# Copying the mixed values of an attention stage out of the accumulator on ScalarE instead of VectorE

## What was changed

The copy `out` leaves VectorE's program and enters ScalarE's. VectorE had it at the head of each unit's step, for the unit four before; ScalarE has it at the head of its step, ahead of the split of the keys, also for the unit four before. Its operands, its waits and its count stay. At the end of the stage the last four copies are put between and behind ScalarE's last two copies of probabilities.

```diff
@@ ScalarE
+                def out(it, j):
+
+                    u, n, h = it * UNITS + j, j // HK, j % HK
+                    act.wait_ge(pv_done, u + 1)
+                    if h == 0:
+
+                        wait(act, o_st[n], it * 16)
+                    at = (6 + j % 2) * BANK + P
+                    nc.scalar.activation(o[n][:, h, :], ps[:, at:at + P], ACT.Copy).then_inc(o_done, 1)
+
                 def body(it, first, last):
                     for j in range(UNITS):
                         u, b = it * UNITS + j, j % 2
+                        if j >= OUT_LAG:
+                            out(it, j - OUT_LAG)
+                        elif not first:
+                            out(it - 1, j - OUT_LAG + UNITS)
                         ahead(split_k, it, j, K_AHEAD, last)
                         if j >= 2:
                             copy_out(it, j - 2)
@@
                 pairs(act, body, last=True)
+                for j in range(UNITS - OUT_LAG, UNITS - 2):
+                    out(PAIRS - 1, j)
                 for j in range(UNITS - 2, UNITS):
                     copy_out(PAIRS - 1, j)
+                for j in range(UNITS - 2, UNITS):
+                    out(PAIRS - 1, j)
 
             @block.vector
             def _(dve):
-                def out(it, j):
-
-                    u, n, h = it * UNITS + j, j // HK, j % HK
-                    dve.wait_ge(pv_done, u + 1)
-                    if h == 0:
-
-                        wait(dve, o_st[n], it * 16)
-                    at = (6 + j % 2) * BANK + P
-                    nc.vector.tensor_copy(o[n][:, h, :], ps[:, at:at + P]).then_inc(o_done, 1)
-
@@
-                        if at(OUT_LAG):
-                            out(*at(OUT_LAG))
                         ahead(rest_k, it, j, K_REST, last)
@@
                 norm(PAIRS - 1, UNITS - 1)
-                for j in range(UNITS - OUT_LAG, UNITS):
-                    out(PAIRS - 1, j)
```

## The program it belongs to

```python
q, k = rope(rmsnorm(x @ Wq.T)), rope(rmsnorm(x @ Wk.T)); v = x @ Wv.T
k_all = concat([k_cache[block_table], k]);  v_all = concat([v_cache[block_table], v])
scores = einsum('bqhd,bkhd->bhqk', q, k_all) * SCALE       # keys past the cached length are masked
probs  = softmax(scores)
o      = einsum('bhqk,bkhd->bqhd', probs, v_all)
x = x + o @ Wo.T
x = x + mlp_with_adapters(x);  x = x + adapter(x);  x = x + linear_with_adapter(x)
```

## The kernel as it stood

| what | value |
|---|---|
| median of 3 runs | 1525.52 us (1525.24 to 1526.2) |
| the profiled execution's own time | 1526.0 us |
| its span in the trace | 1524.2 us |
| TensorE matmul busy, whole span | 1454.4 us (95%) |
| VectorE busy | 1029.0 us (68%) |
| ScalarE busy | 909.7 us (60%) |
| GpSimd busy | 721.1 us (47%) |
| mean granted TensorE clock | 0.988 of full speed |

### One profiled run, no edit

How to read it: one execution, slowest core, us unless ns; L and a number is a source line. 1 busy time by engine, 2 the same in 40 slices (tenths; PEclk the granted TensorE clock), 3 DMA queues, 4 the chain that set the end, 5 groups by cost and what they waited for, 6 DMA issues and landing times. The chain is left out here.

```text
span 1524.2 us, 31472 instructions
## 1 busy us (share of the span) xinstructions
PE 1454.4 (95%) x9132; PEld 1292.2 (85%) x9132; DVE 1029.0 (68%) x2333; ACT 909.7 (60%) x2158; POOL 721.1 (47%) x1009
## 2 busy tenths in 40 slices
PE   5999999969999999999999999989999999999998
PEld 3878888848999999999999999977777788778886
DVE  8989999408999999989999998843322323243324
ACT  5878888617888888878888887742320322123221
POOL 6656565437778777777778777410000022000100
PEclk8999999988999999999999999999999999999999
DMA  5224242585888988888888888675210433432311
GB/s 160 84 84 164 84 161 115 153 271 172 286 284 288 289 284 278 274 260 274 285 284 287 290 285 261 253 287 207 86 79 1 152 113 111 142 115 70 97 55 50
DMA packets 191453, 284.80 MB, mean 187 GB/s; under 512 B 15649, under 2 KB 151073, under 8 KB 185378
## 3 DMA queue, kind: packets, MB, share of 16 engines
q1 hardware_dynamic: 163490, 184.15, 36.8%
q0 software_dynamic: 27904, 99.90, 19.0%
HBM read 239.95 MB, written 44.04 MB: 186 GB/s over the span
## 5 line engine op out<-in xcount | busy, mean ns | idle before, releaser
L839 PE MATMUL ps<-probs_t,v_pages 128*128 128x128 f32 x2048 | 271.4, 276 | 2.0 <-DMA v_pages<-in_v_rows,v_rows_now 2.0
L890 ACT ACTIVATE probs<-probs,low 128x544 f32<-128x544 f32 x256 | 192.1, 750 | 114.9 <-DVE low L934 112.5
L839 PEld LDWEIGHTS ps<-probs_t,v_pages 128*128 128x128 f32 x2048 | 249.0, 192 | 5.8 <-DMA v_pages<-in_v_rows,v_rows_now 2.3
L927 DVE TENSOR_TENSOR k_lo<-k_pages,k_hi 128x576 fp32r<-128x576 f32 x256 | 198.0, 774 | 57.3 <-ACT k_hi L867 57.3
L114 PE MATMUL ps<-k_hi,q_lo 128*128 128x272 f32 x512 | 171.7, 335 | 26.3 <-DVE k_lo L927 17.5
L934 DVE CUSTOM_DVE_ANT_0 probs<-ps,mask 128x544 f32<-128x544 f32 x256 | 182.9, 715 | 0.0
L921 DVE TENSOR_SCALAR probs<-probs,inv 128x544 f32<-128x544 f32 x256 | 150.4, 588 | 37.8 <-PE ps L116 4.0
L114 PE MATMUL ps<-w_qkv_hi,x_lo 128*128 128x512 f32 x384 | 161.3, 420 | 14.1 <-POOL w_qkv_lo L597 8.6
L867 ACT ACTIVATE k_hi<-k_pages 128x576 fp32r<-128x576 f32 x256 | 170.6, 667 | 5.7 <-PEq L294 5.7
L215 POOL DMA_INDIRECT v_pages<-in_v_rows,v_rows_now x128 | 130.9, 1023 | 58.5 <-issue 32.2
L202 POOL DMA_INDIRECT k_pages<-in_k_pages,k_rows_now x128 | 130.6, 1020 | 55.1 <-issue 29.2
(11 more groups left out here) (135 smaller groups left out, 3246.3 us busy)
## 6 DMA issues: line engine op xcount, KB each, us to landing
k_pages<-in_k_pages SPq DMA_DIRECT2D x384, 128.0 KB
q_scratch<-k_pages SPq DMA_DIRECT2D x8, 2048.0 KB, 7.3
q<-q_scratch SPq DMA_DIRECT2D x32, 512.0 KB
o_scratch<-o_t SPq DMA_DIRECT2D x32, 512.0 KB
o_in<-o_scratch SPq DMA_DIRECT2D x16, 1024.0 KB, 8.9
w_qkv<-in_w_qkv SPq DMA_DIRECT2D x11, 1024.0 KB, 8.9
w_gu<-in_w_gu SPq DMA_DIRECT2D x22, 512.0 KB, 3.9
k_pages<-k_scratch SPq DMA_DIRECT2D x64, 128.0 KB
```

Source lines behind the costliest of these rows:

```text
L839: nc.tensor.matmul(dst, vg[n][:, c, h * D:h * D + D], pt[b][:, c, :], start=(c == 0), stop=False)
L890: nc.scalar.activation(p[:, :], p[:, :], ACT.Exp, bias=low[b][:, 0:1], scale=-1.0, accum_out=tot[b][:, :]).then_inc(exp_done, 1)
L927: nc.vector.tensor_tensor(k_lo[j % RING][:, :, :], kg[n][:, :, h, :], k_hi[j % RING][:, :, :], ALU.subtract)\
```

## Measured

Run time went up by 1.6%.

| what | before | after |
|---|---|---|
| median | 1525.86 us (1525.24 to 1526.34, 4 runs) | 1549.87 us (1549.05 to 1554.76, 4 runs) |
| ratio | 1 | 1.0164, 95% interval 1.0143 to 1.0186 |
| profiled execution, its span | 1526.0 us, 1524.2 us | 1549.35 us, 1547.5 us |

The account below looks back on a forecast made before the run. The prediction took TensorE to bound the attention stage, with VectorE close behind. ScalarE overflow of 9 us plus 2 us for the late copy minus 4 us of VectorE relief gave +7 us: 1532 us, range 1516 to 1552.

Parts of the forecast that it names:

- What bounds the stage: Attention stage, 400 to 600 us: TensorE bounds it, busy 197.27 of 200 us, with VectorE close behind at 186.78.
- ScalarE's gaps would overflow, 9 us: ScalarE ahead of the exponential: 0.25 us copies overflow idle gaps averaging 0.45 us by 0.035 us each, 9 us in all.
- The late copy holds up the transpose of the new keys, 2 us: TensorE's transpose of new keys: the copy ends 0.6 us after it was ready, leaving about 0.2 us margin; cost 2 us.
- VectorE's relief gains 4 us: VectorE in the attention stage: losing 256 copies, 72.7 us of busy time, gains only 4 us on the path.
- Slower, 1532 us: Whole kernel: +7 us, to 1532 us; slower given chance 0.50, same 0.23, faster 0.27.

## Review

### Why the direction was right and the reasons were not

The main cause: GpSimd sets the pace of the attention stage, in the kernel before and after, and the change lengthened GpSimd's chain without touching its program. With the copy gone from VectorE's step, VectorE's key subtraction follows the minimum directly and starts 0.2 us sooner in the step. The two engines then fall into a rhythm in which more of GpSimd's instructions begin inside that subtraction and take longer for it. The same GpSimd instructions took 549.8 us instead of 522.8, and the span grew by 23.3 us. The growth lies on that subtraction: between 400 and 950 us the GpSimd instructions that began during it, or less than 0.02 us ahead of it, ran longer than the shortest of their kind by 37.1 us before and 60.5 us after (0.06 us and less not counted); those that began during VectorE's scaling and mask, by 28.7 and 26.4 us. With a copy from the accumulator put back into VectorE's step, and the real copy left on ScalarE, it was 36.9 us, and the kernel took 0.9983 of the time before (0.9959 to 1.0006): the copy missing from VectorE's step was the cost, not the copy's new engine. With zeros written to SBUF in its place the subtraction began as late in the step as before the change, and the kernel took 1.0274 of the time before: the place has to be one in which GpSimd can run.

- **What bounds the stage.** The prediction said TensorE, by its 197.27 us of 200. This step failed. TensorE was nearly full, but once in each sequence it waited for GpSimd's low part of the queries, and started 0.06 to 0.08 us after it each time. GpSimd looked free because its busy share, 158.57 of 200, leaves out the 0.81 us after each index copy and the 0.30 us ahead of each further gather. Between 400 and 900 us of the trace before these came to 87.5 us, 35 in 200; the 20.5 us ahead of the 256 low parts over some 620 us add 6.6 in 200. Together that is 200. With a part of GpSimd's work taken out, the usual sequence of the changed kernel fell from between 20.9 and 21.1 us to between 19.5 and 19.9 us, and the kernels with the copy on ScalarE and on VectorE took 0.9934 and 0.9960 of the time before: the change's cost was gone. The loads of key pages then held up the stage next.
- **ScalarE's gaps would overflow, 9 us.** Wrong: the term is about zero. An extra ScalarE copy of 294 ns in each unit of the kernel before cost nothing (ratio 0.9997, 0.9976 to 1.0017; 9 us would be 1.006), and idle time ahead of the exponential fell from 114.9 to 65.1 us.
- **The late copy holds up the transpose of the new keys, 2 us.** The mechanism is in the trace: TensorE moved back, and that transpose's weights loaded 0.06 us after the copy's end. The idle time ahead of these loads rose from 4.0 to 5.9 us. What that cost in time is not shown. In the run with the accumulator copy put back it was 17.2 us, TensorE waited 13.1 us less ahead of the scores than before, and the kernel was as fast as before.
- **VectorE's relief gains 4 us.** Wrong in sign. Cutting VectorE's copy to one column, with nothing added to ScalarE, made the kernel 0.62% slower (0.45% to 0.79%).
- **Slower, 1532 us.** The sign was right and the time, 1549.87 us, lay inside the range up to 1552. The size was not: +24 us against +7 us. GpSimd, where the time went, was no term of the sum. The sign was luck: it came from the 9 us of overflow, which were not there, and without them the same sum gives -2 us.

The Trainium skill (SBUF — State Buffer, "Who interferes with whom") states that a VectorE instruction with two SBUF inputs contends with a GpSimd instruction that reads SBUF, and that one with at most one SBUF input outside the two-port modes does not. By that rule, the trace agrees on the key subtraction, which has two SBUF inputs (the 37.1 us above), and on the accumulator copy and the minimum, which have none and one: no GpSimd instruction that began during these in the trace before, and more than 0.02 us ahead of the subtraction, was held. The scaling and the mask have one SBUF tensor as input and the zeros have none, and all three held GpSimd; the rule fits them only if they ran in a two-port mode, which no run here shows.

What stays open: why GpSimd and VectorE settle into one rhythm with the copy in VectorE's step and into another without it was seen, not derived; the one-column copy, which made the kernel 0.62% slower, gave a third one.

### What to carry to other kernels

Before work is moved between engines, add up for every engine its busy time and the idle time that is its own (issue, its own earlier instruction): an engine at 79% busy can be full. Removing an instruction from VectorE also moves its neighbours in time, and where GpSimd works beside it, look at which of its instructions will begin inside VectorE's instructions on SBUF tiles (here the key subtraction, the scaling and the mask). When a wait names an engine that had long been done, look for the instruction that ended just ahead, on any engine.

### What the runs showed of the hardware that was not expected

- A 128x4 GpSimd copy of 0.18 us took 0.73 us when it began during VectorE's key subtraction, and 0.87 us when it began with a VectorE memset that the subtraction followed; it ended 0.05 and 0.04 us after the subtraction. The memset made a difference of its own: GpSimd's casts that began 0.13 to 0.15 us ahead of the subtraction took 0.97 to 0.98 us (47 of them) while the memset ran, and 0.29 us (27) while an accumulator copy ran in its place.
- An accumulator copy of 283 ns on VectorE, whose result nobody reads, made the changed kernel faster by about 1.8% (ratios to the kernel before of 0.9983 with it and 1.0164 without it, on different chips).
